# One stacked operand for the low-index spread of a top-k gather

**Trace summary.** One profiled execution on the slowest core, in us unless ns is written; L12 is line 12 of the kernel. 1 busy time (PEld: TensorE's weight loads), 2 busy tenths in 40 slices (PEclk: granted clock), 3 DMA queues, 4 the chain that ended last, 5 costly groups with the idle time before them and its releaser, 6 DMA issues. The chain is left out here.

```text
span 19002.1 us, 547330 instructions
## 1 busy us (share of the span) xinstructions
PE 16032.2 (84%) x137424; PEld 8801.7 (46%) x137424; DVE 17770.0 (94%) x94300; ACT 14299.8 (75%) x35770; POOL 9774.8 (51%) x18251
## 2 busy tenths in 40 slices
PE   8998888888888888888888888888888888888888
PEld 6776444444444444444444444444444444444444
DVE  4445999999999999999999999999999999999998
ACT  2223888787888888888788878788888888888787
POOL 0000555555555555555555555555555555555555
PEclk9998899898989988999899889888998889999888
DMA  1000000000000000000000000000000000000000
GB/s 45 27 29 21 4 5 5 5 5 5 5 5 5 5 5 5 5 5 5 5 5 5 5 5 5 5 5 5 5 5 5 5 5 5 5 5 5 5 5 4
DMA packets 520084, 142.24 MB, mean 7 GB/s; under 512 B 439995, under 2 KB 507926, under 8 KB 516694
## 3 DMA queue, kind: packets, MB, share of 16 engines
q1 hardware_dynamic: 516886, 106.31, 2.9%
HBM read 76.98 MB, written 29.20 MB: 6 GB/s over the span
## 5 line engine op out<-in xcount | busy, mean ns | idle before, releaser
L942 ACT ACTIVATE space<-bank,hrow 128x384 f32<-128x384 f32 x12672 | 7108.9, 582 | 338.1 <-PE bank L646 258.1
L1400 DVE FIND_INDEX8 idx<-vals,left 128x8 uint16<-128x192 f32 x17424 | 5924.5, 353 | 0.0
L1397 DVE MAX8 vals<-left 128x8 f32<-128x192 f32 x17424 | 5321.8, 347 | 0.0
L1404 DVE MATCH_REPLACE8 left<-vals,left 128x192 f32<-128x192 f32 x15840 | 5313.7, 344 | 0.0
L646 PE MATMUL bank<-ab,spread 128*128 128x192 f16 x25344 | 4501.7, 267 | 829.1 <-ACT space L942 739.2
L1130 POOL TENSOR_TENSOR space<-space,mask 128x384 f32<-128x384 f32 x3168 | 2890.4, 912 | 2397.8 <-ACT space L948 2397.7
L646 PEld LDWEIGHTS bank<-ab,spread 128*128 128x128 f16 x25344 | 1959.6, 101 | 4158.8 <-ACT space L942 1681.7
L657 PE MATMUL zbank<-space,xbd 128*32 128x192 f32 x50688 | 3728.0, 369 | 0.3 <-ACT space L942 0.3
L938 ACT ACTIVATE mask<-bank,hrow 128x384 bf16<-128x384 f32 x3168 | 1849.3, 584 | 1744.1 <-PE bank L641 1744.0
L641 PE MATMUL bank<-low,spread_l 128*128 128x192 f16 x12672 | 1795.8, 271 | 1366.9 <-ACT low L929 1207.4
L641 PEld LDWEIGHTS bank<-low,spread_l 128*128 128x128 f16 x12672 | 1094.3, 104 | 2203.4 <-ACT space L942 1706.4
(11 more groups left out here) (167 smaller groups left out, 23012.5 us busy)
## 6 DMA issues: line engine op xcount, KB each, us to landing
space<-in_x SPq DMA_DIRECT2D x64, 594.0 KB, 4.2
xbd<-xn_scratch SPq DMA_DIRECT2D x1584, 6.0 KB, 1.7
h_scratch<-hout SPq DMA_DIRECT2D x64, 148.5 KB
ht<-h_scratch SPq DMA_DIRECT2D x99, 96.0 KB, 1.9
xn_scratch<-xn SPq DMA_DIRECT2D x99, 96.0 KB, 1.7
hres<-h_scratch SPq DMA_DIRECT2D x99, 96.0 KB, 1.9
out<-ot SPq DMA_DIRECT2D x99, 96.0 KB, 1.7
edn<-in_ed_w SPq DMA_DIRECT2D x2, 1152.0 KB
```

The costliest lines, as they stand in the source:

```text
L942: af(onehot[:, j, :], src, ACT.Relu, bias=hrow[:, 0:1]).then_inc(s_oh, 1)
L1397: ve.max(v[e], src[e]).then_inc(dch, 1)
L1400: ins = ve.max_index(idx[:, par, e, 8 * r:8 * r + 8], v[e], src[e])
L1404: ve.match_replace(left[:, e, :], v[e], src[e], LOW).then_inc(dch, 1)
```

**Starting point.**

| what | value |
|---|---|
| time, median of 3 runs | 19022.26 us (19000.29 to 19025.63) |
| profiled execution, its own time | 19003.94 us |
| its span | 19002.1 us |
| VectorE (DVE) busy | 17770.0 us, 94% |
| TensorE (PE) busy | 16032.2 us, 84% |
| ScalarE (ACT) busy | 14299.8 us, 75% |
| GpSimd (POOL) busy | 9774.8 us, 51% |

**Task.**

```python
for i in range(E):                                   # E = 16, D = 192, K = 96
    gate_feature = hidden_states * pe[i] @ gate_w + gate_b
    gate_weight, gate_idx = jax.lax.top_k(gate_feature, K)
    gate_weight = jax.nn.softmax(gate_weight, axis=-1)
    gathered = jnp.take_along_axis(hidden_states, gate_idx, axis=-1)
    y = y + _moe_mlp(gathered * gate_weight, eg_w[i], eu_w[i], ed_w[i])
```

**Modification.** The low indices of tokens 0 to 63 and of tokens 64 to 127 become two operands of 128 rows, each with squares in rows 0 to 63 and indices in rows 64 to 127, as the high ones have it. The matrix `spread_l` is laid out for that and is half as large. GpSimd writes the indices to `low`, now a single buffer, and forms the first half's squares itself; ScalarE makes the other three quarters by two copies and one square of 64 rows each. TensorE does one matmul where it did two.

```diff
-                    spread_l[QT * c + GT * i + t, 0, c, row] = 2.0 * l
-                    spread_l[QT * c + GT * i + t, 1, c, row] = -1.0
+                    token = (QT * c + GT * i + t) % 64
+                    spread_l[token, c, row] = -1.0
+                    spread_l[64 + token, c, row] = 2.0 * l
...
-        low = sb("low", [128, 2, 2, 2, K], F16)
+        low = sb("low", [128, 2, K], F16)
+        lw = sb("lw", [128, 2, 2, 2, K], F16)
...
                         o = banks[1 + n % 2][:, i * D:(i + 1) * D]
-                        for x in range(2):
-                            ins = mm(o, spread_l[:, x, 2 * b + i, :], low[:, par, x, :, :].rearrange("p e k -> p (e k)"),
-                                     start=(x == 0), stop=(x == 1))
+                        ins = mm(o, spread_l[:, 2 * b + i, :],
+                                 lw[:, par, b // 2, :, :].rearrange("p e k -> p (e k)"), start=True, stop=True)
...
-                pe.wait_ge(s_il, P + 1)
-                pe.wait_ge(s_iq, P + 1)
+                pe.wait_ge(s_lq, P + 1)
+                pe.wait_ge(s_iq, P * 3 + 3)
...
             def square_low(P, par):
                 act.wait_ge(s_il, P + 1)
-                af(low[:, par, 1, :, :], low[:, par, 0, :, :], ACT.Square).then_inc(s_iq, 1)
+                af(lw[64:128, par, 0, :, :], low[0:64, :, :], ACT.Copy).then_inc(s_iq, 1)
+                af(lw[64:128, par, 1, :, :], low[64:128, :, :], ACT.Copy).then_inc(s_iq, 1)
+                af(lw[0:64, par, 1, :, :], low[64:128, :, :], ACT.Square).then_inc(s_iq, 1)
...
+                if not (isinstance(P, int) and P == 0):
+                    pool.wait_ge(s_iq, P * 3)
+                pl.tensor_tensor(low[:, :, :], hl[:, :, :], idf[:, :, :], ALU.add).then_inc(s_il, 1)
                 if not (isinstance(P, int) and P < 2):
                     pool.wait_ge(s_sp, (P - 1) * FRONTS)
-                pl.tensor_tensor(low[:, par, 0, :, :], hl[:, :, :], idf[:, :, :], ALU.add).then_inc(s_il, 1)
+                start(s_il, P + 1)
+                pl.tensor_tensor(lw[0:64, par, 0, :, :], low[0:64, :, :], low[0:64, :, :], ALU.mult).then_inc(s_lq, 1)
```

More of the change, by code:

```diff
@@ L59, in constants @@
                 spread[64 + GT * g + t, g, t * GH + h] = 2.0 * h
-    spread_l = np.zeros((128, 2, QUADS, 128), np.float16)
+    spread_l = np.zeros((128, QUADS, 128), np.float16)
     gsel = np.zeros((128, 2, 32), np.float32)
@@ L78, in constants @@
     sel[2, 2:] = 1.0
-    return (ident, spread.reshape(128, HALFG * 128), spread_l.reshape(128, 2 * QUADS * 128),
+    return (ident, spread.reshape(128, HALFG * 128), spread_l.reshape(128, QUADS * 128),
             gsel.reshape(128, 64), hrow, sel)
@@ L110, in build @@
         spread = sb("spread", [128, HALFG, 128], F16)
-        spread_l = sb("spread_l", [128, 2, QUADS, 128], F16)
+        spread_l = sb("spread_l", [128, QUADS, 128], F16)
         gsel = sb("gsel", [128, 2, 32])
@@ L142, in build @@
             (ident[:, :], a["ident"]), (spread[:, :, :].rearrange("p g c -> p (g c)"), a["spread"]),
-            (spread_l[:, :, :, :].rearrange("p a q c -> p (a q c)"), a["spread_l"]),
+            (spread_l[:, :, :].rearrange("p q c -> p (q c)"), a["spread_l"]),
             (gsel[:, :, :].rearrange("p a m -> p (a m)"), a["gsel"]), (hrow[:, :], a["hrow"]),
@@ L290, in build @@
         s_il = sem("index_low")
-        s_iq = sem("index_low_squared")
+        s_iq = sem("low_shifted")
+        s_lq = sem("low_in_place")
         s_sp = sem("front_spread")
```

**Estimate beforehand.** VectorE's sorting, 21.4 of 21.6 us a pair, was taken to bound the token stage; a loop some 0.4 us shorter could return at most 31.6 us. Expected 19,010 us against 19,002, range 18,960 to 19,075 us.

**After the run.** The kernel now needs 7.0% more time.

The changed kernel takes 20333.44 us (median of four runs, 20324.74 to 20358.94) against 19013.71 us for the kernel before (four runs too): a ratio of 1.0699, 95% interval 1.0686 to 1.0711. That is 7% slower, 1,320 us, where no change was forecast. The profiled execution took 20358.94 us, its span is 20357.0 us, and the mean granted TensorE clock of the span fell from 0.901 to 0.831.

A forecast was written before the change was run, and what follows sets the result against it.

The forecast's parts named there:

- that loop sets the end only where VectorE waits for it: Token stage: the loop of ScalarE, TensorE and GpSimd affects the time only in VectorE's waits; at most 0.17% returns.
- VectorE's 31.6 us of waiting for other engines: Token stage: VectorE's waits ended by ScalarE's exponentials, 16.7 us, and TensorE's down product, 14.9 us; the most that can return.
- the loop of ScalarE, TensorE and GpSimd should come out some 0.4 us shorter per pair: Each pair of the token stage: TensorE's matmul saving against ScalarE's added passes, estimated to shorten the loop some 0.4 us.
- 1.13 us saved on TensorE: Two of four matmuls go in each of four blocks per pair, at 0.14 us each; ScalarE's 2.2 us mask wait shrinks.
- 0.73 us of added passes on ScalarE: ScalarE gains two 64x192 passes of 0.36 us each, about 0.73 us per pair; the next pair's first spread matmul waits.
- The slow side: Half the added 0.73 us reaches VectorE's exponentials wait in 792 pairs: 290 us, near 19,310 us; slower by over 0.2%: 0.18.

**Why the prediction was wrong.**

The prediction was no change, 19,010 us; measured were 20,333 us, 7% more.

**The step that failed first: "that loop sets the end only where VectorE waits for it".** It is true of what a shorter loop can bring, and it was taken for what a longer loop may cost. VectorE's 31.6 us of waiting for other engines said that the loop was no longer than the sort. They did not say how much shorter. ScalarE's idle 4.2 us a pair looked like reserve and was not: it was spent waiting for TensorE, and TensorE's for ScalarE, inside a loop that ran at VectorE's pace almost exactly. With 18% of VectorE's work left out, the kernel before still took 18,952 us, 64 us less than before: the reserve was 0.08 us in each of 792 pairs. Everything that made the loop longer than that went straight into the time.

**The step with the wrong sign: "the loop of ScalarE, TensorE and GpSimd should come out some 0.4 us shorter per pair".** This was 1.13 us saved on TensorE less 0.73 us of added passes on ScalarE. The pair went from 21.6 to 23.3 us. Of the 1.13 us that the saved matmuls were to give back to ScalarE's wait ahead of the mask, 0.6 us came (2.2 to 1.6 us). ScalarE's passes were priced at 0.73 us, each near the 0.363 us measured, but they stand where TensorE has nothing else to do: its wait there grew from 1.5 to 2.3 us a pair.

**What was left out altogether: the clock.** The durations were taken as fixed, and they are not. The granted clock of the stage fell from 0.90 to 0.82. Over twenty pairs of each kernel, with means of 0.91 and 0.83, the time at the half level rose from 3.9 to 7.9 us a pair, an estimate from these means. TensorE, with eight matmuls fewer, was busy 19.0 us a pair in place of 18.1. The Trainium skill, "TensorE: Matmul & The Clock Gate", section "Part 1: The HAM clock gate (the "warmup" mystery)", says that "the default state is throttled, and activity releases the throttle", and has two states, 1.2 and 2.4 GHz. The trace agrees on the two levels: 1 us windows show 1.00 or 0.50, with mixed values only in those where it changes. In the pair read closely in each kernel the low windows begin behind TensorE's idle and thinly fed stretch at its start, and the clock is back at 1.00 after windows in which TensorE was busy nearly throughout.

**The main cause**, then: the two passes that ScalarE gained, in a row at the end of a pair, in a loop without reserve. With one pass in place of three the changed kernel took 19,450 us, so the two passes account for 883 of the 1,320 us. With the matmuls put back and three passes kept it still took 20,161 us. They cost through their own time in the loop and through TensorE's clock, which is low for about twice as long. That the clock has a large part in it shows where 20 useless matmuls were put into TensorE's idle time ahead of each pair: all three passes kept, the kernel took 19,039 us at a clock of 0.948, so filling took away 1,294 of the 1,320 us. That clock is above the 0.901 of the kernel before, which was not run with its idle time filled; what the passes cost at an unchanged clock was not measured.

**How much is clock and how much the passes' own time** can be estimated from three runs. From the changed kernel (20,333 us, 0.831) to the same with the idle time filled and VectorE's work shortened (18,905 us, 0.953) are 1,428 us for 0.122 of clock, 11.7 us per 0.001. The clock's fall from 0.901 to 0.831 is then worth some 820 us, and of the 1,381 us that the changed kernel stands above the loop before (18,952 us) some 560 are left, 0.71 us a pair, close to the 0.73 us priced for the passes. It is a rough estimate: it takes a straight line between two kernels, the changed kernel was not run with VectorE's work shortened, and what is left also holds the matmuls saved and the 436 us that stay with one pass. Other pairs of runs give other slopes: putting the matmuls back gained 173 us for 0.031 of clock (5.6 us per 0.001), moving two of the passes behind the last front gained 344 us for 0.014 (24.6 us). And three runs with nearly the same clock lie 1,000 us apart: the changed kernel with the matmuls put back (0.862, 20,161 us), the changed kernel with one pass (0.863, 19,450 us), and the kernel before with GpSimd's product and half of the low-index matmuls (0.864, 19,158 us). So the mean clock alone does not set the time, and how the loss divides between clock and passes is argued, not shown.

**The matmuls taken away, meant as the gain, were none.** In the kernel before, leaving out half of the low-index matmuls with nothing added gave 19,059 us against 19,022 in the same set of runs, 0.21% slower, at a clock of 0.877.

**The slow side was named, and too small.** The prediction told of the added passes reaching VectorE, at 0.37 us a pair and through its wait for the exponentials, 290 us. It was 1.7 us a pair, and it came through the wait for the down product, 14.9 us before and 1,227.9 us after.

**What stays open.** One pass in place of three still left 436 us. In the kernel before, the product that the change adds on GpSimd gave 19,010 us when added alone (no cost), and with half of the low-index matmuls left out as well 19,158 us, 145 us slower; some 290 us were not assigned. Nor is it settled which part of TensorE's idle time sets the clock back: with two of the three passes moved behind the last front, its first wait was 1.79 us, as before the change, and the kernel still took 19,989 us at a clock of 0.845.

**What to carry to other kernels.**

An engine that is 99% busy proves that the others keep up with it, not that they have time to spare; before work is moved into their loop, shorten the busy engine's work in a trial and see whether the time follows. The Trainium skill, "Perfetto Trace Analysis", section "Identifying the Most-Contended Engine", says that the engine of the highest occupancy is the most contended one and is to be optimized first; here that was VectorE, and 18% less work on it brought 0.34%, so the measurement decides: with two pacemakers within 0.4% of each other, each hides the other. And a term of the sum that is TensorE's time holds at its clock only: look at the granted clock of the stretch, and at what the change does to TensorE's idle time, ahead of counting matmuls.

**What the runs showed of the hardware.**

Taking matmuls away made a kernel slower (19,022 to 19,059 us, clock 0.901 to 0.877), and adding 20 useless ones per pair made another 6.4% faster (20,333 to 19,039 us, clock 0.831 to 0.948). The records of VectorE's operations also vary between runs without a change in the work: a MAX8 is 347 ns long before the change, 420 ns after, and 405 ns in the run with the idle time filled, which is as fast as the kernel before; with the sort shortened as well it is 342 ns. VectorE's busy time in the stage, of 773 or 774 pairs, is 16,541, 16,584 and 16,527 us in the first three. The longer records overlap: between 4,000 and 18,000 us of the run with the idle time filled, the busy times of its three largest groups alone add up to 14,723 us, where VectorE was busy 13,851 us in all. So their mean is not a price.
